# Re-laying the table of steps of a pipelined graph-attention loop: values on ScalarE, five head buffers, copies by slot

### What is the reference?

```python
# x (16, 512, 256), adj (16, 512, 512); D = 256, F = 128, H = 8, HD = 32
for k in range(2):                                    # the "L" layers 0 and 1
    q = x @ Wq[k].T + bq[k]; kk = x @ Wk[k].T + bk[k]
    attn = softmax(where(adj == 0, -1e10, q @ kk.T / sqrt(F)))
    ctx = where(adj == 0, 0, attn) @ x @ Wc[k].T
    x = layer_norm(x + ctx, ln_g[k], ln_b[k])
q, k, v = (x @ Wq + bq), (x @ Wk + bk), (x @ Wv + bv) # split into 8 heads of 32 ("H")
attn = softmax(where(adj == 0, -inf, q @ k.T / sqrt(HD)))
h = (attn @ v) @ Wo + bo
out = layer_norm(h + x, gamma, beta)
```

### Which lines change?

The bias of the values is taken out of their eviction: since the attention rows sum to one, it is sent once through the output weights (job C, in the prologue) and added to the shift of the residual. The eviction of V is then a plain scaled copy, done by ScalarE, into one of two buffers by graph. The exponentials of the heads have five buffers in turn in place of four by head. V is split over tiles 18 and 37; the four AV parts of layer 1 go to tiles 38 and 39 of one body and 0 and 1 of the next, and the first two of the first body into the prologue. A list by slot says which transposed tiles VectorE copies: six in a body, where there were ten; ScalarE copies the others. Some other jobs move by a tile or two.

```diff
--- before
+++ after
 AHEAD = 4
+PT_RING = 5
 MASKS = 3
...
 LOOP_JOBS = [
-    ("AV", (1, 2), "i+1", 1, (0, 0, 1, 1)),
+    ("AV", (1, 2), "i+1", 1, (None, None, 0, 1)),
     ("N", None, "i+1", 1, (4,)),
...
     ("AV", (0, 1), "i+2", 0, (14, 15, 16, 17)),
-    ("QH", (2, 0), "i+1", 1, (19, 19)),
+    ("V", (0, 2), "i+1", 0, (18, 37)),
+    ("QH", (2, 0), "i+1", 1, (19, 21)),
     ("N", None, "i+2", 0, (18,)),
     ("R", None, "i", 1, (22,)),
-    ("OG", (1, 2), "i", 1, (23, 24, 26)),
+    ("OG", (1, 2), "i", 1, (22, 24, 26)),
     ("QK", (0, 2), "i+2", 1, (27, 28)),
...
     ("WO", (0, 2), "i", 0, (32, 34)),
-    ("V", (1, 2), "i+1", 0, (36, 37)),
+    ("AV", (1, 2), "i+2", 1, (38, 39, None, None)),
 ]
...
      [("QK", (2, 0), 1, 1), ("XW", (1, 2), 1, 1)],
-     [("M", None, 2, 0, (1,)),
+     [("C", (0,), 0, 0, (1,)),
+      ("M", None, 2, 0, (1,)),
       ("QH", (0, 1), 0, 0, (3, 3)),
       ("QH", (1, 2), 0, 1, (3, 3)),
-      ("V", (1, 2), 0, 0, (3, 3))]),
+      ("V", (1, 2), 0, 0, (3, 3)),
+      ("AV", (1, 2), 1, 1, (3, 3, None, None))]),
     (4, [("H", 0, 0), ("H", 1, 0), ("H", 2, 0)],
...
 TAIL_JOBS = [
-    ("AV", (1, 2), "i+1", 1, (0, 0, 0, 0)),
+    ("AV", (1, 2), "i+1", 1, (None, None, 0, 0)),
     ("R", None, "i", 0, (3,)),
...
 PRO_TILES = NT * sum(len(slots) for _, slots, _, _ in PRO_BLOCKS)
-PARTS = {"AV": 4, "OG": 3, "R": 1, "N": 1, "S": 1, "B": 1, "D": 1, "M": 1}
-DVE_TILES, LAST_DVE_TILES = (3,), (1, 3)
+PARTS = {"AV": 4, "OG": 3, "R": 1, "N": 1, "S": 1, "B": 1, "C": 1, "D": 1, "M": 1}
+PRO_SLOTS = sum(len(slots) for _, slots, _, _ in PRO_BLOCKS)
+LOOP_COPIES = [(), (3,), (3,), (), (3,), (), (1, 3), (3,), (), ()]
+PRO_COPIES, TAIL_COPIES = [(3,)] * PRO_SLOTS, [(3,)] * 5 + [(1, 3)] * 8
+DVE_COPIES = PRO_COPIES + LOOP_COPIES * LOOPS + TAIL_COPIES
...
         bv1 = sb("bv1", [P, D])
+        bv_wide = sb("bv_wide", [P, DC, P])
         gain = sb("gain", [P, 3, D])
...
         stack = sb("stack", [P, H, 2, N], fp16)
-        v1 = sb("v1", [P, NT, D])
-        pt_h = sb("pt_h", [P, 4, NT, N])
+        v1 = sb("v1", [P, 2, NT, D])
+        pt_h = sb("pt_h", [P, PT_RING, NT, N])
         rb = sb("rb", [P, N])
...
         bias_added = sem("bias_added")
+        bv_ready, bv_through, shift_ready = sem("bv_ready"), sem("bv_through"), sem("shift_ready")
         scaled, weights_hi, weights_ready = sem("scaled"), sem("weights_hi"), sem("weights_ready")
...
-        LAST_SLOTS = slots_before(LOOPS) + len(TAIL_SLOTS) - H
...
-            return r in (LAST_DVE_TILES if isinstance(q, int) and q >= LAST_SLOTS else DVE_TILES)
+            return r in DVE_COPIES[q]
...
             mine = [t for t in range(NT) if by_dve(q, t) == by_dve(q, r)]
-            before = q * (len(DVE_TILES) if by_dve(q, r) else NT - len(DVE_TILES))
-            if isinstance(q, int) and q >= LAST_SLOTS:
-                more = (q - LAST_SLOTS) * (len(LAST_DVE_TILES) - len(DVE_TILES))
-                before += more if by_dve(q, r) else -more
+            by_dve_before = sum(map(len, DVE_COPIES[:q]))
+            before = by_dve_before if by_dve(q, r) else NT * q - by_dve_before
             return copied_dve if by_dve(q, r) else copied_act, before + mine.index(r) + 1
+        def pt_of(b, n):
+            return pt_h[:, (H * b + n) % PT_RING]
...
                                  for half in range(PARTS.get(name, 2))]
-                ordered = sorted((k, n, half) for n, row in enumerate(jobs) for half, k in enumerate(row[4]))
+                ordered = sorted((k, n, half) for n, row in enumerate(jobs)
+                                 for half, k in enumerate(row[4]) if k is not None)
                 for k, n, half in ordered:
...
                 pool.wait_ge(gained[s], c + 1)
+                if norm == 1 and early(c, 3):
+                    pool.wait_ge(shift_ready, 1)
                 pool.tensor_tensor(dst[:], dst[:], h, ALU.add).then_inc(ln_done[s], 1)
...
                         pe.wait_ge(bias_ready, 1)
+                    if name == "C":
+                        pe.wait_ge(shift_ready, 1)
                     if name == "QK":
...
                     pe.wait_ge(wide_ready, 1)
-                    for n, w in enumerate((raw["wc0"][:, DC * D:], raw["wv1"])):
-                        for c in range(DC):
-                            pe.matmul(wide[:, n * D:(n + 1) * D], shift_wide[:, n, c],
-                                      w[:, c * D:(c + 1) * D], start=c == 0, stop=c == DC - 1)
+                    for c in range(DC):
+                        pe.matmul(wide[:, 0:D], shift_wide[:, 0, c], raw["wc0"][:, (DC + c) * D:(DC + c + 1) * D],
+                                  start=c == 0, stop=c == DC - 1)
                     for n, raw_n in enumerate(("wq0", "wk0")):
...
                         for g in range(DC):
-                            last = shift_through(2 + 2 * n + g, lambda c: raw[raw_n][:, c * D:(c + 1) * D], g * P, 1)
+                            shift_through(2 + 2 * n + g, lambda c: raw[raw_n][:, c * D:(c + 1) * D], g * P, 1)
+                    pe.wait_ge(biases_in, 16 * N_BIASES_IN)
+                    for g in range(DC):
+                        for c in range(DC):
+                            pe.matmul(sums[:, 6 + g:7 + g], raw["wv1"][:, c * D + g * P:c * D + (g + 1) * P],
+                                      shift_c[:, 1, c:c + 1], start=c == 0, stop=False)
+                        last = pe.matmul(sums[:, 6 + g:7 + g], bv1[0:1, g * P:(g + 1) * P], ident[0:1, 0:1],
+                                         start=False, stop=True)
                     last.then_inc(bias_sums, 1)
+                if name == "C":
+                    out_bank = bank(banks[0], before)
+                    pe.wait_ge(bv_ready, 1)
+                    pe.wait_ge(weights_in, 16 * N_WEIGHTS_IN)
+                    for g in range(DC):
+                        last = pe.matmul(out_bank[:, 0:D], bv_wide[:, g], wo1[:, g], start=g == 0, stop=g == DC - 1)
+                    last.then_inc(bv_through, 1)
                 if name == "QK":
...
                                 last = pe.matmul(out_bank[h * HD:(h + 1) * HD, 2 * r * P:2 * (r + 1) * P],
-                                                 v1[:, t, col:col + HD], pt_h[:, h, t, 2 * r * P:2 * (r + 1) * P],
+                                                 v1[:, b % 2, t, col:col + HD], pt_of(b, 4 * g + h)[:, t, 2 * r * P:2 * (r + 1) * P],
                                                  start=t == 0, stop=t == NT - 1)
...
                 act.wait_ge(transposed, NT * q + r + 1)
-                dst = (pt_l[:, 0] if kind == "L" else pt_h[:, n % 4])[:, :, r * P:(r + 1) * P]
+                dst = (pt_l[:, 0] if kind == "L" else pt_of(b, n))[:, :, r * P:(r + 1) * P]
                 act.activation(dst, ps_t[r % 2][:], ACT.Copy).then_inc(copied_act, 1)
...
                         .then_inc(r_wide_ready, 1)
-                if banks is None or name == "B":
+                if banks is None or name in "BC":
                     return
...
                         .then_inc(xw_hi, 1)
+                if name == "V":
+                    act.wait_ge(done["V"], 2 * b + half + 1)
+                    act.activation(v1[:, b % 2, 2 * half:2 * half + 2].rearrange("p t d -> p (t d)"), bank, ACT.Copy,
+                                   scale=1 / UP).then_inc(v_ready, 1)
                 if name == "QH":
...
                 dve.wait_ge(transposed, NT * q + r + 1)
-                dst = (pt_l[:, 0] if kind == "L" else pt_h[:, n % 4])[:, :, r * P:(r + 1) * P]
+                dst = (pt_l[:, 0] if kind == "L" else pt_of(b, n))[:, :, r * P:(r + 1) * P]
                 dve.tensor_copy(dst, ps_t[r % 2][:]).then_inc(copied_dve, 1)
...
                         dve.tensor_scalar(bias, bias, UP, None, ALU.mult)
+                    dve.tensor_copy(bv_wide[:], sums[:, 6:8].unsqueeze(2).to_broadcast([P, DC, P])).then_inc(bv_ready, 1)
                     dve.tensor_scalar(bx1[:], wide[:, 0:D], UP, None, ALU.mult).then_inc(bx1_hi, 1)
...
                     lower = slice(P // 2, P)
-                    dve.scalar_tensor_tensor(bx1[lower], wide[lower, 0:D], UP, bx1[lower], ALU.mult, ALU.subtract)
-                    dve.tensor_tensor(bv1[:], bv1[:], wide[:, D:2 * D], ALU.add).then_inc(bias_ready, 1)
+                    dve.scalar_tensor_tensor(bx1[lower], wide[lower, 0:D], UP, bx1[lower], ALU.mult, ALU.subtract)\
+                        .then_inc(bias_ready, 1)
+                if name == "C":
+                    dve.wait_ge(bv_through, 1)
+                    dve.wait_ge(bo_added, 1)
+                    dve.tensor_tensor(shift[:, 1], ps_j[banks[0]][:, 0:D], shift[:, 1], ALU.add).then_inc(shift_ready, 1)
                 if name == "W" and half == 1:
...
                     make_mask(b, l)
-                if name in "SDBWM":
+                if name in "SDBCWM":
                     return
...
                         .then_inc(lo_ready[j], 1)
-                if name == "V":
```

(4 more changed lines are left out.)

### What does the profiler show before the change?

How to read it: one execution, slowest core, us unless ns; L and a number is a source line. 1 busy time by engine, 2 the same in 40 slices (tenths; PEclk the granted TensorE clock), 3 DMA queues, 4 the chain that set the end, 5 groups by cost and what they waited for, 6 DMA issues and landing times.

```text
span 1255.5 us, 28019 instructions
## 1 busy us (share of the span) xinstructions
PE 1172.8 (93%) x9440; PEld 848.7 (68%) x9440; DVE 1023.2 (82%) x2767; ACT 883.9 (70%) x2024; POOL 482.6 (38%) x337
## 2 busy tenths in 40 slices
PE   5877999999999999999999999999999999999796
PEld 2754767677676767776676776767677676767564
DVE  4676788898888888888888888889888888987686
ACT  3246786767777677787767777776777777677674
POOL 1360235432443543345344334534343353333320
PEclk9899999999999999999999999999999999999999
DMA  8125171524416053251705325161532615122311
GB/s 235 34 51 134 36 168 35 137 66 100 104 43 177 24 147 68 77 126 35 186 18 129 91 69 135 35 173 30 124 83 75 142 35 168 36 68 68 97 39 34
DMA packets 170685, 114.03 MB, mean 91 GB/s; under 512 B 107184, under 2 KB 152240, under 8 KB 170544
## 3 DMA queue, kind: packets, MB, share of 16 engines
q1 hardware_dynamic: 168384, 104.37, 33.4%
q0 software_dynamic: 2160, 7.87, 1.8%
HBM read 61.87 MB, written 25.17 MB: 69 GB/s over the span
## 4 chain that ended last, share of the span: by engine, by line
PE 62%; DVE 21%; issue 7%; ACT 6%; DMA 2%; POOL 0%; DVEq 0%; SPq 0%; ACTq 0%; POOLq 0%
PE ps_j L745 21%; PE ps_t L758 16%; PE ps_j L848 9%; DVE masked_s L991 6%; PE ps_s L731 6%; PE ps_s L737 5%; PE ps_j L865 4%; ACT probs L899 3%; DVE y_l L1136 2%; DVE pt_l L1026 2%; DVE parts L1144 2%; DVE stats_L L1011 2%; ACT parts L948 1%; PE ps_j L856 1%; ACT pt_h L905 1%
## 5 line engine op out<-in xcount | busy, mean ns | idle before, releaser
L991 DVE CUSTOM_DVE_ANT_0 masked_s<-ps_s,mask 128x512 f32<-128x512 f32 x640 | 426.7, 681 | 62.1 <-PE ps_s L737 60.0
L899 ACT ACTIVATE probs<-masked_s,nm_h 128x512 f32<-128x512 f32 x512 | 367.6, 718 | 118.6 <-DVE nm_h L991 117.5
L758 PE MATMUL ps_t<-ident,probs 128*128 128x128 f32 x2560 | 392.7, 276 | 36.3 <-ACT pt_h L905 19.4
L758 PEld LDWEIGHTS ps_t<-ident,probs 128*128 128x128 f32 x2560 | 304.2, 142 | 130.8 <-ACT probs L899 61.9
L905 ACT ACTIVATE pt_h<-ps_t 128x512 f32<-128x512 f32 x376 | 221.3, 589 | 102.7 <-PE ps_t L758 99.3
L737 PE MATMUL ps_s<-stack 128*128 128x512 f16 x512 | 194.8, 381 | 8.0 <-DVE nm_h L991 5.8
L745 PE MATMUL ps_j<-xw,pt_l 128*128 128x256 f16 x1536 | 184.1, 274 | 0.0
L745 PEld LDWEIGHTS ps_j<-xw,pt_l 128*128 128x128 f16 x1536 | 151.2, 98 | 27.8 <-issue 0.6
L590 POOL TENSOR_TENSOR rstd_L<-var_eps_L,minus_half 128x4 f32<-128x4 f32 x32 | 32.8, 1024 | 301.8 <-DVE var_eps_L L1021 301.8
L848 PE MATMUL ps_j<-pt_h,v 128*32 128x256 f32 x2048 | 123.6, 382 | 1.7 <-DVE pt_h L998 1.7
L590 POOL TENSOR_TENSOR rstd_F<-var_eps_F,minus_half 128x4 f32<-128x4 f32 x16 | 16.3, 1018 | 278.1 <-DVE var_eps_F L1021 278.1
(11 more groups left out here) (109 smaller groups left out, 1609.9 us busy)
## 6 DMA issues: line engine op xcount, KB each, us to landing
stack<-bounce SPq DMA_DIRECT2D x256, 128.0 KB, 3.1
bounce<-parts SPq DMA_DIRECT2D x64, 256.0 KB, 2.6
adj_t<-adj_dram SPq DMA_DIRECT2D x30, 512.0 KB, 5.1
x<-x_dram SPq DMA_DIRECT2D x16, 512.0 KB, 3.9
out_dram<-y_f POOLq DMA_DIRECT2D x15, 512.0 KB, 3.4
stack<-adj_dram SPq DMA_DIRECT2D x2, 512.0 KB, 5.6
pt_h<-l_wc SPq DMA_DIRECT2D x2, 256.0 KB, 4.2
xt<-ys SPq DMA_TRANSPOSE x32, 4.3
```

Source lines behind the costliest of these rows:

```text
L758: last = pe.transpose(ps_t[r % 2][:, t], probs[:, r, t * P:(t + 1) * P], ident[:])
L899: act.activation(probs[:, r], masked_s[:, r], ACT.Exp, bias=nm[:, n, r:r + 1], scale=-1.0, accum_out=total[:, n, r:r + 1]).then_inc(exps, 1)
L991: dve.tensor_tensor_reduce(out=masked_s[:, r], in0=ps_s[scores_bank(pos)][:], in1=m[:, r], scale=-scale, scalar=NONE_LEFT, op0=ALU.add, op ...
```

### How long did it take before?

| what | value |
|---|---|
| median of three runs | 1256.43 us (1255.84 to 1258.05) |
| profiled execution, its time and span | 1257.2 us, span 1255.5 us |
| TensorE matmul busy | 1172.8 us (93%) |
| VectorE busy | 1023.2 us (82%) |
| ScalarE busy | 883.9 us (70%) |
| GpSimd busy | 482.6 us (38%) |
| DMA queue q1, share of 16 engines | 33.4% |

### Faster or slower?

Faster: a run takes 2.9% less time than it did.

| kernel | median | range | ratio to before |
|---|---|---|---|
| before, beside it | 1256.13 us | 1254.70 to 1258.05 (4 runs) | 1 |
| changed | 1220.31 us | 1219.88 to 1221.33 (4 runs) | 0.9713 (95%: 0.9698 to 0.9728) |

The account below looks back on a forecast made before the run. TensorE was taken to bound the loop, with VectorE making it wait; three quarters of a 25 us ceiling, 19 us, less perhaps 1 us in the prologue, made about 1238 us, predicted between 1226 and 1254 us.

Parts of the forecast that it names:

- TensorE bounds the loop, and VectorE makes it wait: Loop: in 80 us TensorE is busy 77.97 us and VectorE 67.91 us, so at most 2.03 us can be won.
- two stretches of a body: Tile 13's transposes to tile 23's, tile 35's to the next body's first: chain mostly through VectorE; both should regain TensorE's pace.
- the new jobs at these tiles: First stretch gets half the values' product for half of layer 1's; separate product parts at tiles 38 and 39 end tile-0 pairs.
- The ceiling of 25 us: Loop, some 1000 us of the span: at most 2.03 us in 80 can be won, about 25 us.
- The discount to three quarters of the ceiling: Loop: about three quarters of the 25 us counted on as gain, 19 us.
- ScalarE's load: Loop bodies: ScalarE gets six operations of about 589 ns, 3.5 us, rising to about 63 us in 80, below TensorE.
- the way to the other side: Tiles 16 to 23: exponentials late behind new evictions, each of 14 bodies half a microsecond longer, 1263 us; chance of slower 0.14.
- Prologue: Prologue: half of one product and a small bias product added, perhaps 1 us not given back in the tail.

### Why the direction was right and the size wrong

**The main cause.** The loop was held by two limits in the same places, each enough by itself to keep a body near 73.7 us (73.59 and 73.73 us with one of them left, 73.82 with both): VectorE's queue, and stretches of two to three tiles without a job of TensorE. The change removes both. Between 150 and 1100 us TensorE was idle for 26.9 us before, 26.7 us with the new order alone, 26.3 us with the new division of work alone, and 0.3 us with both. With the engines' work put back and the new order kept, the kernel took 1256.93 us; with the old order and the new division of work, 1255.09 us; with both new, 1220.31 us, against 1256 to 1257 us before. No share of the 36 us belongs to one half alone: the waits overlap, so while one limit stands the other's removal only lets engines wait longer elsewhere. In the new order, the values' eviction put back on VectorE costs 7.0 us and the copies 27.3 us; with VectorE relieved, both QH halves at tile 19 with tiles 20 to 22 bare cost 22.9 us, and the AV parts back in pairs with the body's last two tiles bare 20.2 us.

**"TensorE bounds the loop, and VectorE makes it wait".** The first half held: after the change TensorE was busy 80.00 of 80 us. The second half was incomplete. The chain before ran through VectorE in two stretches of a body because VectorE was the later of two waits; taking 4.1 us a body from VectorE alone uncovered a wait for ScalarE's copies (1.35 us a body) and one for the low part of a transposed tile (0.67 us). The prediction took the new jobs at these tiles as an addition to the relief; they were a condition of it.

**The ceiling of 25 us: the step that put the time out of range.** It was taken from TensorE's visible idle time, 2.03 us in 80, over 1000 us of the loop. The body in fact lost 2.74 us (73.82 to 71.08), 38.4 us in 14 bodies, so the ceiling was 13.4 us too low, more than two thirds of the miss: the span fell by 36.8 us where 18 were forecast. In one body before (500.55 to 574.37 us) TensorE was busy for 71.78 us, 2.04 us idle, or 28.6 us in 14 bodies: the 80 us were longer than a body and held the waits of one, and 14 bodies are 1033 us. The other 0.70 us a body, 9.8 us in all, lay inside what was counted as busy, if TensorE's own work in a body was 71.08 us before as well (590 products there, 591 after). A scores product is recorded with 0.38 us where the chain before passes on after 0.21 us:

```profile
574.16 0.21 PE ps_s L737
```

In a row of matmuls the rest overlaps the next one, and ahead of a wait it covers the wait's first part. In TensorE's timeline before, the next transposes begin 0.29 us after a scores product, 0.08 us late, and no idle time is shown:

```profile
534.39 0.38 PE L737 MATMUL ps_s<-stack 128*128 128x512 f16 x1
534.68 0.63 PE L758 MATMUL ps_t<-ident,probs 128*128 128x128 f32 x4
```

The Trainium skill, "Perfetto Trace Analysis", section "Identifying the Most-Contended Engine", says that matmul busy share does not tell well how close TensorE is to its roofline, the best that the chip allows, and names MFU (arithmetic done as a share of the peak) and the share of weight loads instead. The traces agree on the first: between 150 and 1100 us matmul busy rose by 2.9% (923.10 to 949.72 us), weight loads by 4.2% (674.63 to 702.85 us), and the body's pace by 3.9% (73.82 / 71.08). They bear out the weight loads only in part: with the new order alone these rose by 1.4% (to 683.82 us), and the pace by 0.3% (73.82 / 73.59).

**The discount to three quarters of the ceiling.** All of it came back: in the changed kernel TensorE's waits between 150 and 1100 us sum to 0.3 us. The prediction gave no reason for the discount, and it made up the other 6 us of the miss.

**ScalarE's load and the way to the other side.** ScalarE was forecast at about 63 us in 80 and measured 64.40, with TensorE still full. Six more operations of 588 to 591 ns do no harm in the new order. The feared wait, exponentials late between tiles 16 and 23, is real in the old one: with only the QH pair put back to tiles 19 and 19 and OG to start at 23, the kernel took 1243.24 us, with 1.50 us of waiting for ScalarE in each body. The order of the changed kernel avoids it by QH at 19 and 21 and OG from 22.

**Prologue.** About 1 us was forecast to stay lost, and it was about 1.6: the loop's first product of the heads' values came 3.7 us later, and some 2.1 us came back in the tail, which lost the two AV parts that the prologue gained (2.6 us by their length).

### What carries over to other kernels?

Where engines pass tiles round in order, look for the second limit before pricing the first: ask of every stretch what would end the wait next if the named engine were free. Moving work off an engine and spreading the bottleneck's jobs can each be worth 2 us or nothing, and together 3%; test both alone and together. The ceiling is the bottleneck's own work in a body, summed from the chain's pieces, and not its busy time.

### What was not expected of the hardware?

In the new order a VectorE operation on 128x4 values, `some_l`, takes 709 ns on average between 150 and 1100 us where it took 165 ns. In every second case it lasts until a two-input operation of GpSimd ends. GpSimd's and VectorE's timelines of the changed kernel:

```profile
556.47 2.35 POOL L609 TENSOR_TENSOR y_f<-y_f,shift 128x1024 f32<-128x1024 f32 x1
```

```profile
557.56 1.29 DVE L1159 TENSOR_SCALAR some_l<-sum_l 128x4 f32<-128x4 f32 x1
```

GpSimd ends at 558.82 us, VectorE at 558.85. The Trainium skill, "SBUF — State Buffer", section "SBUF: two separate sides", has GpSimd and some VectorE operations share a pair of ports under an exclusive lock, the later one blocked for the whole of the other; these two rows agree, but no run takes the GpSimd operation away. It costs VectorE about 1.1 us a body, most of the reason why its busy time in a body fell only from 62.56 to 60.00 us, 2.6 us where 4.1 were taken off; with TensorE full, it costs no time. The kernel with the new order and VectorE's old load has it too (709 ns) and has `some_l` on its chain with 2%, and with only the ten copies put back it is 1018 ns on average. So this may be part of why the order alone brought nothing and of the 27.3 us of the copies; how much is open.
